# A megakernel of four GNN and four FFN layers: the engines' orders of turns redrawn as one cycle in seven segments

### What does this kernel compute?

```python
x = x + gnn0(_layernorm(x), adj, ...)   # 3 steps of a gated graph network (GRU)
x = x + ffn0(_layernorm(x), ...)        # mixture of 8 experts, top 2
x = x + gnn1(_layernorm(x), adj, ...)   # graph attention, one head
x = x + ffn1(_layernorm(x), ...)        # 8 heads, attention over 64 slices
x = x + gnn2(_layernorm(x), adj, ...)   # mean of the neighbours' messages
x = x + ffn2(_layernorm(x), ...)        # Mamba-2 block, 4 chunks of 128
x = x + gnn3(_layernorm(x), adj, ...)   # two layers of masked attention, 4 heads of 32:
#   scores = q @ k.T / sqrt(32); where(adj > 0, scores, -1e9); softmax over 512; @ v
x = x + ffn3(_layernorm(x), ...)        # the router picks 255 of 512 rows for an MLP
# x: (16, 512, 128) f32, adj: (16, 512, 512) int32
```

### What was edited?

No instruction of the computation is changed, and no wait. The five tables of turns are replaced, and the loop that plays them goes over seven segments in place of five. The segments before the repeated one are now shaped like it with lanes left out (`a` alone, then `a` and `e`, then all three), and so are those behind it. The repeated segment is played 13 times before and after. The constant products stand at other places. Counts for TensorE, by segment:

| before | quarters | turns a, e, l | after | quarters | turns a, e, l |
|---|---|---|---|---|---|
| 1 | 134 | 34, 5, 0 | 1 | 70 | 33, 0, 0 |
| 2 | 376 | 68, 207, 120 | 2 | 247 | 34, 90, 0 |
| | | | 3 | 175 | 34, 106, 102 |
| 3, played 13 times | 83 | 34, 106, 117 | 4, played 13 times | 68 | 34, 106, 117 |
| 4 | 275 | 0, 106, 121 | 5 | 287 | 1, 106, 117 |
| 5 | 411 | 0, 0, 110 | 6 | 424 | 0, 16, 117 |
| | | | 7 | 64 | 0, 0, 15 |
| whole program | 2,275 | | whole program | 2,151 | |

The repeated segment of TensorE and the loop (the rest of the tables is left out):

```diff
 PE_TURNS = (
...
-    ("laVVVlllllelaVVVVVVVVVVVVVVVVVVVValeleaeallllelllallaaeaVVVVVVVVVVVVVVVVlllelleeeleeeleleeeeeeleeleeelleeaeeee"
-     "aeeelllleeelleleleeeeleeeeeeealeeleeelalaaleleeealeealealallaelllleaelelaelleellllelllllllleaeeeleallelaalllal"
-     "eelaelllallelleeleeelallaellellelllleellelleaaeeeellllaleleeeleeleeeellllVVVVVVVVVVVVVVVVVVVVVVVVVVVVVVVVVVVVV"
...
+    ("lleleVVVVVVVVeeeelllllleaeeeleeleeeellllVVVVVVVVVVVVVVVVVVVVVVVVVVVVVVVVVVVVVVVVVVVVVVVVeeeeVVllllellllalaleaa"
+     "llaalllelaeealeleeleelaeleeeeaallleleleeeellleeeeeelllleaeeeeeaeeelleleleellleleeeeleaaeeelleeaalalalleeeeleel"
+     "elllallellaelaelFFFFFeFFFFFlleellellellllallllaeleeeaellaelalllaleelaalellallelleeleelelalallellellllelee"),
...
@@ -409,13 +416,13 @@
             run["p"] = prepare() if prepare else iter(())
             for lane in run:
                 next(run[lane], None)
-            for h in range(graphs + 1):
-                for turn in turns[min(h, 2) if h < graphs - 1 else h - graphs + 4]:
+            for h in range(graphs + 3):
+                for turn in turns[min(h, 3) if h < graphs else h - graphs + 4]:
                     if turn in QUARTERS:
                         keep_quarter(QUARTERS.index(turn))
                     else:
                         next(run[turn], None)
-            for which in "pael":
+            for which in run:
                 for _ in run[which]:
                     pass
 
```

More of the change, by code:

```diff
@@ L79 @@
 SP_TURNS = (
[L80 to L84, removed]
+    (""),
+    ("a"),
+    ("ea"),
+    ("lela"),
+    ("lela"),
+    ("lel"),
+    ("ll"),
 )
 PE_TURNS = (
[L87 to L96, removed]
@@ L97 @@
-    ("laVVVlllllelaVVVVVVVVVVVVVVVVVVVValeleaeallllelllallaaeaVVVVVVVVVVVVVVVVlllelleeeleeeleleeeeeeleeleeelleeaeeee"
-     "aeeelllleeelleleleeeeleeeeeeealeeleeelalaaleleeealeealealallaelllleaelelaelleellllelllllllleaeeeleallelaalllal"
-     "eelaelllallelleeleeelallaellellelllleellelleaaeeeellllaleleeeleeleeeellllVVVVVVVVVVVVVVVVVVVVVVVVVVVVVVVVVVVVV"
[L100 to L110, removed]
+    ("pppaaaaaapaaapaapppaapaaaaaaRRRRRRRaRRRRRRRaaVVVVVVVVVVVVVVVVVVVVVaVVVVVVVaVVVVVVVaaaaVVVVVVVaaVVVVVVVaVVVVVVV"
+     "aa"),
@@ new lines @@
+    ("VVVVVVVVVVVVVVVVVVVVVaVVVVVVVVVVVVVVVVVVVVVVVVVVVVVVVVVVVVVVVVVVVVVVVVeeeeVVVVVVVVeaVVVVVVVaeaaaaeaeeaeeeeeaee"
+     "eeeaaeeeeeeeeeeeeeaeeeeeaeeeeeeeeeeeeeaaeeeeeaaVVVVVVVaaVVVVVVVVeeeeVVVVVVVeeVVeaVVVVVVVVVVVVVVVVVVVVVVVVVVVVV"
+     "VeaVVVVVVVeaeVVVVVVVeVVVVVVVeeeeaVVVVVVVVVVVVVVVVVVVVVVVVVVVVaVVVVVVVVVVVVVVVVVVVVeeeeaeaeaaeeaaeVVVVaeVVVVVVV"
+     "VVVVVVeeeeeaaVVVVVVVVVeVVVVVVVeVVVVVVVeee"),
+    ("VVVVVVVVVeVVVVVVVVeVVVVVVVeeeeVVVVVVVVVVVVVVVVVVVVVVVVVVVVVVVVVVVeaeeeVVVVVVVeeeeeeVVVVVVVVVVVVVVVVVVVVVVVVVVV"
+     "VVVVVVVVVVVVVVVVVVVVVVVVVVVVVVVVVVVVVVVVVlllleeeellVVVVVellVVVVVVVllaVVVVVVVVVVVVVVVVVVVaeaallaalllelaeealelee"
+     "leelaeleeeeaallleleleeeellleeeeeelllleaeeeeeaeeelleleleellleleeeeleaaeeelleeaalalalleeeeleelelllallellaelaelFF"
+     "FFFeFFFFFlleellellellllallllaeleeeaellaelalllaleelaalellallelleeleelelalallellellllelee"),
@@ new lines @@
+    ("lleleVVVVVVVVeeeelllllleaeeeleeleeeellllVVVVVVVVVVVVVVVVVVVVVVVVVVVVVVVVVVVVVVVVVVVVVVVVeeeeVVllllellllalaleaa"
+     "llaalllelaeealeleeleelaeleeeeaallleleleeeellleeeeeelllleaeeeeeaeeelleleleellleleeeeleaaeeelleeaalalalleeeeleel"
+     "elllallellaelaelFFFFFeFFFFFlleellellellllallllaeleeeaellaelalllaleelaalellallelleeleelelalallellellllelee"),
+    ("lleleVVVVVVVVeeeelllllleaeeeleeleeeellllVVVVVVVVVVVVVVVVVVVVVVVVVVVVVVVVVVVVVVVVVVVVVVVVeeeeVVllllelllllleVVVV"
+     "VVVVVVVVVVVVVVVVVVVVVVVlllVVVVVVVVVVVVVlVVVleleelelBBBBBBBBBBeeleeleleeeeJJJJJJJJJJJJJJJJJJJJJJJJJJJJlllelelee"
+     "eellleeeeeelllleeeeeeeeelleleleellleleeeeleVVVVVVVVVVVVeeelVVleeBBlFFFFFFFFFFFFFFFFFFFFFlJJJJlleeeeBBleeleFFFF"
+     "lllBBBBBBBllellBBBBBBelBBBelFFFFFFFeFFFFFlleellellelllllllleVVVVVVVVVVVVVleeeVVVVVVVellelFFFFFFFFFFFFlllBBBBBB"
+     "BleelFFFFFFFFFFFlellBBBBBBBBBBllelleeleelellJJJJJJJJJJJJJllellellllelee"),
@@ new lines @@
+    ("lleleVVVVVVVVeeeelllllleeeeleeleeeellllVVVVVVVVVVVVVVVVVVVVVVVVVVVVVVVVVVVVVVVVVVVVVVVVVVVVVVVVVVVVVVllllVVVVV"
+     "VVllllVVVVVVVllVVVVVVVVVVVVVVVVVVVVVVVVVVVVVVVVVVVlllVVVVVVVVVVVVVlVVVlllllBBBBBBllBBBBBBBBBBBBBBBBBBBBBBBBBBB"
+     "BBBBBBBBBBBBBBBBBBBBBBBBBBBBBBlllllllVVlVVVVVVVVVVVVVVVVVVVVVVVVVVllllVVVVVVVVVVVVVVVVVVVVVVVVVVVVVVVVVVVVVVVV"
+     "VVVVVVVVVVVllllVVVVVVVllllVVVVVVVVVVVVVlVVVVVVVVVVVVVVVVVVVVVVVVlllllllllllllllllllFFFFFFFFFFFFFFFFFFFFFFllllJ"
+     "JJJJJllllJJJJJllllVVVVVVVVVVVVVlVVVVVVVVVVVVVVVVVVVVVVVVlllllllllllllllllllFFFFFFFFFFFFFFFFFFFFFFllllJJJJJJlll"
+     "lJJJJJl"),
@@ L111 @@
+    ("lllVVVVVVVVVVVVVVVVVVVVVVVVVVVVVVVVVVVVVVVVVVllllVVVVVVVllVVVVVVVVllVVVVVVVllll"),
 )
 ACT_TURNS = (
[L113 to L117, removed]
@@ L118 @@
-    ("lllleelleelllleeellllllelleeeeleeeeeeleeleelllllllllleleellleleeleeeeeleleellellllllelellllellllllelelllelelee"
-     "llelllllellleeeellelelllllllllllll"),
-    ("llllllllllllllllllllllllllllllllllllllllllllllllllllllllllllllllllllllll"),
+    ("aapaaaaaaaaaaaaa"),
+    ("eeeaeaeeeeeaeeeaeaeeeeaeeeeaeaeeeeeeeeeeeeeeeaaeaaeeeeeaeeeaeeaeeeee"),
+    ("elleelellllllaeallllleeeelealellelllleaeaeeeleaeeelealellllllllalleleelllleeleeeeeleeleellellalalllealaellllle"
+     "lllllleeelllaelelelaellllllelalleeeellel"),
@@ L121 @@
+    ("elleelellllllalealllllleeeelealellelllleaeaeeeleaeeelealellllllllalleleelllleeleeeeeleeleellellalalllealaellll"
+     "lelllllleeelllaelelelaellllllelalleeeellel"),
+    ("elleelelllllllelllllleeeelelellelllleeeeeleeeelelelllllllllleleelllleeleeeeeleeleellellllllelelllllelllllleeel"
+     "llelelelellllllellleeeellel"),
+    ("elllllllllllllllllllllllllllllllllllllllllllllllllllllllllllllllllllllllllllllllllll"),
+    ("ll"),
 )
 DVE_TURNS = (
-    ("aaaaaaaaaaaaaapppappaaaaapappppaappaaa"),
@@ L124 @@
[L124 to L135, removed]
+    ("aaaaaaaaaaapaaappappaapaaapppapppaapapaap"),
+    ("aaeaaeeeeeaeaaeeeeeeaaeeeaeeeeaaeaeaaeeeeeeeaeeeeeeeeeaeaeaaaeeeeeeeeeeeeeeeaeeeeeeeeaaaeeeeeaeeeeeeaeeee"),
@@ new lines @@
+    ("eaaeaaeeeeelleeelleeeaeaaeeeeelelllllllalaleelllllelaleeeealalellllllalellaaelllllelellelellllelllelaeleelllel"
+     "llllleelleeeaelalllllellallalaeeeeeeelllllleleellllellelleellealleelleleeeleealalllalleellelelelaeeeeellelllal"
+     "eeee"),
+    ("lelllaaelalaeeeeelleeellleleeaeaaeeeeelelllllllalaleelllllelaleeeealalellllllalellaaelllllelellelellllelllelae"
+     "leelllelllllleelleeeaelalllllellallalaeeeeeeelllllleleellllellelleellealleelleleeeleealalllalleellelelelaeeeee"
+     "llelllaleeee"),
@@ L136 @@
+    ("lelllelaleeeeelleeellleleeeeeeeelellllllllleelllllelleeeellelllllllellelllllelellelellllellleleleelllellllllee"
+     "lleeeellllllellllleeeeeeelllllleleellllellelleellelleelleleeeleelllllleelleleleleeeeellelllleeee"),
+    ("lellllleeeelleelllllllllllllllllllllllllllllllllllllllllllllllllllllllllllllllllllllllllllllllllllllllllllllll"
+     "lllllllllllllllll"),
+    ("llllllll"),
 )
 POOL_TURNS = (
-    ("aeaeeee"),
-    ("eeeelaellllllllellllllllllllellllellleleelelllllllle"),
-    ("lallelllllllellllllllllllelllelelllleeellllllllle"),
@@ L141 @@
-    ("llellllllllellllllllllllellelllellleleell"),
-    ("lllllllelllllllllllllllllllllllllllllllllllllll"),
+    ("ae"),
+    ("aeeeeeeeele"),
+    ("lalllllllellllllllllllellllelellleeelllllllllele"),
+    ("lallllllllellllllllllllellllelellleeelllllllllele"),
+    ("lllllllllellllllllllllellllelellleeelllllllllel"),
+    ("llllllllllllllllllllllllllllllllllllll"),
+    ("l"),
 )
```

### What does the profiler show before the change?

How to read it: one execution, slowest core, us unless ns; L and a number is a source line. 1 busy time by engine, 2 the same in 40 slices (tenths; PEclk the granted TensorE clock), 3 DMA queues, 4 the chain that set the end, 5 groups by cost and what they waited for, 6 DMA issues and landing times.

```text
span 3140.3 us, 59956 instructions
## 1 busy us (share of the span) xinstructions
PE 3033.1 (97%) x23268; PEld 2138.3 (68%) x23268; DVE 2203.2 (70%) x7047; ACT 1669.9 (53%) x3346; POOL 668.6 (21%) x788
## 2 busy tenths in 40 slices
PE   7999999999999999999999999999999999999998
PEld 4776676766667576666767667676766757667786
DVE  3466777767777776777777677776777777676654
ACT  1436556554655655466465645655465565546544
POOL 0011313123131311313132131312213131221312
PEclk8999999999999999999999999999999999999999
DMA  3000000000000000000000000000000000000000
GB/s 127 18 8 15 1 25 1 25 1 5 21 1 25 1 25 1 5 21 1 24 1 8 18 1 24 1 25 1 5 21 1 25 1 8 1 5 5 2 8 5
DMA packets 28762, 40.50 MB, mean 13 GB/s; under 512 B 1344, under 2 KB 17728, under 8 KB 28224
## 3 DMA queue, kind: packets, MB, share of 16 engines
q1 hardware_dynamic: 28480, 36.67, 3.6%
HBM read 28.28 MB, written 4.19 MB: 10 GB/s over the span
## 4 chain that ended last, share of the span: by engine, by line
PE 80%; DVE 7%; ACT 7%; issue 3%; POOL 1%; DMA 1%; SPq 0%; DVEq 0%; ACTq 0%
PE ps L457 61%; PE ps L1090 7%; PE ps L935 6%; ACT scratch L1098 6%; DVE scratch L1924 2%; PE ps L464 2%; PE ps L635 1%; PE ps L821 1%; DVE scratch L1420 1%; POOL scratch L2155 1%; PE ps L601 1%; DVE scratch L1941 1%; DVE xn L1423 1%; ACT L1098 1%; DVE scratch L1426 1%
## 5 line engine op out<-in xcount | busy, mean ns | idle before, releaser
L1098 ACT ACTIVATE scratch<-scratch 128x512 f32<-128x512 f32 (+4 forms) x832 | 566.6, 692 | 119.8 <-DVE scratch L1924 94.7
L457 PE MATMUL ps<-scratch 128*128 128x128 f32 (+6 forms) x4608 | 527.6, 378 | 27.8 <-DVE scratch L1420 8.8
L457 PEld LDWEIGHTS ps<-weights_sb,scratch 128*128 128x128 f32 (+3 forms) x3840 | 451.8, 182 | 121.9 <-issue 103.9
L2155 POOL TENSOR_SCALAR scratch<-scratch 128x512 f32<-128x512 f32 x512 | 368.0, 736 | 736.7 <-DVE scratch L1931 736.1
L457 PE MATMUL ps<-weights_sb,scratch 128*128 128x128 f32 (+3 forms) x3840 | 489.3, 276 | 0.8 <-DVE scratch L1578 0.5
L1098 ACT ACTIVATE scratch<-ps,weights_sb 128x512 f32<-128x512 f32 x368 | 253.4, 689 | 403.4 <-PE ps L457 403.2
L457 PE MATMUL ps<-xT,weights_sb 128*128 128x512 f32 x864 | 440.2, 605 | 10.6 <-ACT scratch L1098 10.6
L457 PEld LDWEIGHTS ps<-scratch 128*128 128x128 f32 (+5 forms) x4608 | 333.9, 159 | 170.7 <-issue 78.6
L1924 DVE CUSTOM_DVE_ANT_0 scratch<-ps,nomask 128x512 f32<-128x512 f32 x512 | 335.4, 683 | 24.0 <-PE ps L457 24.0
L935 PEld LDWEIGHTS ps<-weights_sb,scratch 128*128 128x128 f32 x2048 | 226.8, 140 | 162.8 <-issue 89.0
L935 PE MATMUL ps<-weights_sb,scratch 128*128 128x128 f32 x2048 | 307.2, 278 | 12.6 <-ACT adjf L1098 5.8
(11 more groups left out here) (174 smaller groups left out, 4656.9 us busy)
## 6 DMA issues: line engine op xcount, KB each, us to landing
adj<-adj SPq DMA_DIRECT2D x16, 1024.0 KB, 5.4
weights_sb<-weights SPq DMA_DIRECT2D x1, 4605.0 KB, 21.8
x_in<-x SPq DMA_DIRECT2D x16, 256.0 KB, 5.7
scratch<-scratch SPq DMA_DIRECT2D x32, 128.0 KB, 2.3
out<-x SPq DMA_DIRECT2D x16, 256.0 KB, 2.3
scratch<-raw SPq DMA_DIRECT2D x1, 1645.0 KB, 11.5
weights_sb<-weights SPq DMA_DIRECT2D x1, 499.0 KB, 5.5
scratch<-raw SPq DMA_DIRECT2D x1, 384.0 KB, 3.8
```

Source lines behind the costliest of these rows:

```text
L457: return pe.matmul(o, lhsT, rhs, start=start, stop=stop, **k)
L1098: return act.activation(o, a, func, **k)
L2155: pool.tensor_scalar(p, p, cut(g, G3_RI + n, 1), 1.0, ALU.mult, ALU.mult).then_inc(s["att_p"], 1)
```

### How fast was the old version?

| | |
|---|---|
| median of 3 runs | 3141.73 us (3141.57 to 3142.94) |
| profiled execution | 3142.11 us, its span 3140.3 us |
| TensorE (PE) busy | 3033.1 us, 97% |
| VectorE (DVE) busy | 2203.2 us, 70% |
| ScalarE (ACT) busy | 1669.9 us, 53% |
| GpSimd (POOL) busy | 668.6 us, 21% |
| granted TensorE clock, mean | 0.996 of full speed |
| constant products (line 1090) | 4,550, 277.6 us busy |

### What was predicted before the run?

TensorE was taken to bound the kernel. From 3141.7 us, 21 us off for fewer constant products and 8 us on for head and tail gave 3129; 4 us less idle gave 3125 us, range 3095 to 3152.

### Faster or slower?

New time over old: 1.0055, so slower.

The changed kernel takes 3158.69 us (median of 4 runs, 3157.61 to 3159.78) against 3141.65 us for the kernel before beside it (3140.47 to 3142.94): ratio 1.0055, 95% interval 1.004 to 1.007. It is 17 us slower. The forecast was 3125 us, range 3095 to 3152.

A forecast was written before the change was run, and what follows sets the result against it.

The forecast's parts named there:

- The bound: In the repeating part TensorE is busy for 874.67 of 900 us at full clock, so it bounds the kernel.
- thirty constant products fewer, 1.8 us a period: Steady segment cut from 83 to 68 quarters: 23 us over thirteen segments, about nine tenths counted as gain, 21 us.
- if they were surplus: Condition on the steady segments' gain: removed constant products are surplus, or the new order puts real work in their place.
- The large block of 88 products in a period: In each period, a large block of 44 quarters of constant products was said to stay.
- the real work of a period stays as it is, 170.6 us: TensorE's period of 185.7 us less 5.2 idle and 9.9 of constant products leaves 170.6 us, said to stay unchanged.
- 0.3 us of idle time a period won by the new order: In the repeated segment, the better-drawn order of five engines wins some 0.3 of 5.2 us idle per period, 4 us in all.
- Head and tail: Outside the steady segments quarters grow from 1,196 to 1,267, 142 products or 8.5 us; all 8 us taken as loss.
- The named way to the other side: TensorE meets ScalarE or VectorE results about 1.5 us later per period, plus longer tail: 3160 us; no chance of its own.
- all slower outcomes: Whole kernel slower by over 0.2%: chance 0.17, against 0.70 faster and 0.13 within 0.2%.

### Why was the prediction wrong?

**The main cause.** The forecast was 3125 us, the time 3158.69 us (the kernel before: 3141.65). TensorE works through a fixed order and waits for results of the other engines, and these waits, not the number of products that it plays, set the length of a period. The constant products that were taken out had stood in such waits, so they gave nothing back, and the new order of real work made the waits longer. From the start of a product to the start of the next, the constant products take 1.55 us a period less than before and the same real products, with the waits among them, 2.4 us more: +0.85 us a period, 11.0 us in thirteen.

One source of the longer waits is shown. At the seam, where the last lane ends a graph and starts the next, the new order puts the experts' norm ahead of the last lane's norm on VectorE. The last lane's first product starts 4.50 us after the store of the previous graph in place of 2.92. The same exchange of norms, put alone into the kernel before, moved that product to 4.51 us, made TensorE wait 1.53 us, made every product of the period start 1.56 to 1.59 us later and the kernel take 3166.91 us, some 6 us of them from four periods in which the granted clock fell as well. Undone in the changed kernel, it took 3154.42 us, 4.3 less. In the new order the exchange is thus worth 0.35 of the 0.85 us: the last lane is 1.58 us late at the seam and only 0.08 us late at 97 us after the store, and falls back again from there on.

**The bound was read right, what it means was not.** TensorE is busy for 97% of the span, the forecast said, so it bounds the kernel and a shorter busy time is a shorter period. But part of that busy time is constant products, and those stood in waits. With all of them out of the repeated part of the kernel before, the waits in their place were 4.85, 2.04 and 1.76 us where the products had taken 5.0, 2.24 and 1.93 us, the kernel took 3167.99 us, and the period went from 185.75 to 187.73 us. No real product started sooner; all of the 2.0 us came of a granted clock at half behind the first of these waits. A busy row can't tell a product that delays another from one that fills a wait.

**The step that failed: thirty constant products fewer, 1.8 us a period, of which nine tenths, 21 us in all, were counted as gain.** The count was right (166 to 136 in a period, 9.93 to 8.42 us busy), the gain was not: where a gain of 21 us was counted, the thirteen periods lost 11.0 us. The forecast had a condition, "if they were surplus", and went on as though it were met; the trace before already held what bears on it, in what TensorE's next real product needed and when that was ready. The large block of 88 products in a period, said to stay as it is, even grew to 96.

**With it failed the step that the real work of a period stays as it is, 170.6 us.** TensorE's busy time without the constant products went from 170.51 to 172.23 us with the same 1,166 real products. The records of products overlap (four of 128 columns take 0.60 us, eight 1.05), so a wait shorter than the overlap counts as busy. Products of one form follow each other at the same spacing in both kernels, so the growth is put down to such short waits and not to the work; that is an estimate, as no view separates them.

**Another step that failed: 0.3 us of idle time a period won by the new order, 4 us in all.** Idle time grew by 0.64 us a period. The order was judged by the aim of its drawing and not by a wait of the trace.

**Head and tail.** All 8 us of more constant products outside the repeated part were taken as loss. Measured: 0.9 us ahead of the first store and 4.3 us behind the last repeated one, 5.2 us. The constant products of the last two graphs' stretches grew from 32.96 and 57.26 to 34.87 and 60.56 us, 5.2 us of work over a stretch 4.7 us longer, so they do not show by themselves that they caused it. The sign was right, the size too large.

**The named way to the other side was what happened.** It was that TensorE meets results of ScalarE or VectorE later, with less filling and more waiting, 3160 us. The forecast gave 0.17 to all slower outcomes. Its 1.5 us a period was too much, 0.85 was measured, and its place was not named. That 3160 lies near 3158.69 us is in part luck: thirteen times 1.5 us and the tail on top come to more than its 18 us.

**The table loads are a small part.** The new order sets GELUs of the experts between the exponentials of the Mamba block, and ScalarE loads tables 10 times a period in place of 7. With the exponentials left out of the changed kernel it loads them 6 times, the kernel took 3155.30 us and the period 186.40 us, so the reloads are worth 0.20 of the 0.85 us. One load in the wrong place costs more than all of those: the same edit in the kernel before moved one load to just ahead of a result that TensorE waits for, and each period grew by 1.18 us. A load is 1283 ns in the changed kernel's trace, for 157 of them 201.4 us. The Trainium skill, "ScalarE: Activation LUTs", section "What ACT_TABLE_LOAD costs", gives about 1283 ns for the load, which the trace agrees with, and 1380 ns of drain beside it; in the trace of the kernel before an activation ended at 1341.66 us, the load took from 1341.68 to 1342.96 and the next activation started at 1342.97, so no drain of that size shows and the measurement decides.

**What stays open.** The exchange of norms (0.35) and the reloads (0.20), each measured alone, leave 0.3 us of the 0.85 a period; whether the two add up was not tried. The traces point to VectorE's queue: it runs without a pause from the store to the Mamba convolution, which starts at 11.52 in place of 9.21 us. With four router turns moved behind the convolution it started at 10.50 us and TensorE's wait behind it fell by 0.34 us, but a mask came 1.33 us too late and the kernel took 3172.71 us. So the queue is shown to hold the convolution up, and not that the remaining 0.3 us are its price. The 5.2 us outside the repeated part were not tried by a run.

### What carries over to other kernels?

Before counting filler as time to be won, look at what the next real product waits for: take the filler out of one stretch and read the wait that stands in its place. Where several in-order engines hand work to each other, compare the place where one item ends and the next begins first, by the offset of the first product from the previous store, since one exchanged norm on VectorE, busy for 136.5 of 185.75 us, cost the kernel before its whole 1.5 us in every period. A drawn order is tight on every engine at once: of five edits that moved turns, four made the kernel they were made to 16 to 25 us slower, one of them as it was meant to, so move one turn only with the time by which its reader needs it.

### What did the runs show of the hardware?

The granted clock fell at waits that filling had covered. At a TensorE wait of 4.85 us, with no products in it, it went to 1.2 GHz for 6.83 us in each period, and six products of 512 columns took 4.79 us where they had taken 2.84. The Trainium skill, "TensorE: Matmul & The Clock Gate", section "Part 1: The HAM clock gate", puts it that "the default state is throttled, and activity releases the throttle", with the same two levels; the trace agrees. By that rule filler has a worth beyond its place in a wait, and here, with all of it gone, a period was 2.0 us longer.

Behind a wait of 1.53 us at the seam the clock fell too, but only in four of thirteen periods (188.75 in place of 187.30 us, at half for 3.41 us). A loss that comes in some periods alone is easily missed when one period is read.
